# Gated delta attention and an FP4 feed-forward on one core: another order on every engine, two operations on another engine

## The chip, the core and the metric

The kernel runs on one core of a Trainium2 chip. The metric is the time of one execution on the device, in microseconds, as the median of several runs.

## The reference

Eight sequences of 1024 tokens with 256 channels pass through one pre-norm block: a gated delta-rule attention, and a feed-forward whose weights and activations are rounded to FP4 in blocks of 16.

```python
qkv = (x @ Wqkv.T).reshape(B, T, 3, H, DH)      # H = 16 heads of DH = 16
q, k, v = l2norm(qkv[:, :, 0]), l2norm(qkv[:, :, 1]), qkv[:, :, 2]
alpha, beta = sigmoid(x @ Wg.T + bg), sigmoid(x @ Wb.T + bb)
def step(S, inp):
    q_t, k_t, v_t, a_t, b_t = inp
    Sk = einsum('bhij,bhj->bhi', S, k_t)
    S = a * (S - b * Sk[..., :, None] * k_t[..., None, :]) + b * v_t[..., :, None] * k_t[..., None, :]
    return S, einsum('bhij,bhj->bhi', S, q_t)
...
x = x + attention(layernorm(x))                 # outs @ Wout.T
h = silu(fp4_linear(xn, w_gate)) * fp4_linear(xn, w_up)     # xn = layernorm(x), 704 hidden
x = x + fp4_linear(h, w_down)
```

## The kernel before

The 1024 steps are cut into 64 tiles of 16 steps by 8 sequences, 128 rows each, and every engine runs its own written list of operations (`turn(n)`), one turn for each tile, with operations of several tiles in one turn. Within a tile the recurrence is solved in closed form: a Gram matrix is built on TensorE, sent through DRAM into another layout (`store_gram`, `load_lane`), decayed and scaled, and its unit triangular 16x16 blocks are inverted in `ta` by VectorE (`fours`, `eights`, `whole`); the inverse goes through DRAM again (`store_ta`, `load_tpa`) to TensorE (`solve`, `attend`). From tile to tile the state `S` runs through `read_low/high`, `turn_rd`, `residual`, `solve`, `keep_w`, `update` and `state`. The next tile's `decayed_gram` writes into the same `ta` that `store_ta` reads, and `load_lane` stands behind `store_ta` in the one DMA-issuing list. Semaphores tie the lists together; each engine takes its own list strictly in order.

Of the kernel before, what the change touches and what calls it, by code (L numbers as in the profile page):

```python
# [6 lines left out]
I32 = mybir.dt.int32  # L7
# [48 lines left out]
def build(nc, x, w_proj, gate_bias, w_out, w_gu, w_down, out):  # L56
# [32 lines left out]
    with ExitStack() as ctx:  # L89
# [132 lines left out]
        gram_done = sem("gram_done")  # L222
# [6 lines left out]
        scales_ready = sem("scales_ready")  # L229
# [29 lines left out]
        gc_ready = sem("gc_ready")  # L259
        update_half = sem("update_half")  # L260
# [20 lines left out]
        xq_turned = sem("xq_turned")  # L281
        gu0_ready = sem("gu0_ready")
        gu1_ready = sem("gu1_ready")
# [21 lines left out]
        w_loaded = sem("w_loaded")  # L305
        gu_a_mag = sem("gu_a_mag")
        gu_a_taken = sem("gu_a_taken")
        gu_a_quantised = sem("gu_a_quantised")
        gu_b_maxed = sem("gu_b_maxed")
        gu_b_inverted = sem("gu_b_inverted")  # L310
        gu_b_scaled = sem("gu_b_scaled")
        gu_b_added = sem("gu_b_added")
        down_w_mag = sem("down_w_mag")
        down_w_quantised = sem("down_w_quantised")
        gu_w1_turned = sem("gu_w1_turned")
        gu_w1_kept = sem("gu_w1_kept")
        gu_w2_turned = sem("gu_w2_turned")
        gu_w2_kept = sem("gu_w2_kept")
        gu_w3_turned = sem("gu_w3_turned")
        gu_w3_kept = sem("gu_w3_kept")  # L320
        gu_w4_kept = sem("gu_w4_kept")
        gu_w5_turned = sem("gu_w5_turned")
        gu_w5_kept = sem("gu_w5_kept")
        gu_w6_turned = sem("gu_w6_turned")
        gu_w6_kept = sem("gu_w6_kept")
        gu_w7_turned = sem("gu_w7_turned")
        down_w0_turned = sem("down_w0_turned")
        down_w0_kept = sem("down_w0_kept")
        down_w1_turned = sem("down_w1_turned")
# [62 lines left out]
        def _(sp):  # L392
            def load_projection():
                sp.dma_start(wprojT[:], w_proj.rearrange("(c p) n -> p c n", p=P)).then_inc(wproj_loaded, 16)
                sp.dma_start(bias[:], gate_bias.broadcast_to([P, NG])).then_inc(wproj_loaded, 16)
# [5 lines left out]
            def load_gate_up_b():  # L401
                sp.dma_start(w_gu_rows[:, GU_A:GU].rearrange("p (j k) -> p j k", k=D),
                             w_gu[GU_A_ROWS:F2].rearrange("(j p) k -> p j k", p=P)).then_inc(wgb_loaded, 16)
# [4 lines left out]

            def load_out_weights():
                sp.dma_start(woutT[:], w_out.rearrange("(c p) n -> p c n", p=P)).then_inc(w_loaded, 16)  # L410
# [5 lines left out]
            def load_tpa(m):  # L416
                sp.wait_ge(ta_stored, 16 * (m + 1))
                if at_an_end(m):
                    sp.wait_ge(w_half, m)
                    sp.wait_ge(w_done, m)  # L420
# [20 lines left out]
            def load_xc(m):  # L441
                if at_an_end(m):
                    sp.wait_ge(x2_ready, m)
                sp.dma_start(xc[:], x[m]).then_inc(xc_loaded, 16)  # L444

# [5 lines left out]

            def head():
                load_xc(0)
                load_xa(0)
                load_projection()
                load_gate_up_a()
                load_xa(1)
                load_gate_up_b()
                load_down()
                load_xa(2)  # L460
                store_gram(0)
                load_out_weights()
                load_lane(0)
                load_xa(3)
                store_gram(1)
                store_ta(0)
                load_xa(4)
                load_lane(1)
                load_tpa(0)
                load_xa(5)  # L470
                store_gram(2)
                load_lane(2)
                store_ta(1)
                load_tpa(1)
                load_xa(6)
                store_gram(3)
                load_xc(1)
                store_ta(2)
                load_lane(3)
                load_tpa(2)  # L480
                store_gram(4)
                load_xc(2)
                load_lane(4)
                store_ta(3)

            def turn(n):
# [4 lines left out]
                at(n, store_ta)  # L491
                at(n - 1, load_xc)
                at(n + 1, load_lane)
# [7 lines left out]
        def _(pool):  # L501
# [46 lines left out]
            def gates(m):  # L548
                pool.wait_ge(tanh_ready, m + 1)
                nc.gpsimd.tensor_scalar(gate_ab[:].rearrange("p g o c -> p (g o c)"), half_t[:], 0.5, 0.5, ALU.mult, ALU.add).then_inc(gates_ready, 1)  # L550

            def chunk_decays(m):
                if at_an_end(m):
                    pool.wait_ge(gam_ready, m + 1)
                nc.gpsimd.tensor_tensor(gcm[:, m & 1], head_of[:], gam[:, 0, STEPS - 1:STEPS].broadcast_to([P, H]), ALU.mult).then_inc(gcm_ready, 1)
# [16 lines left out]
            def rstd_of_c(m):  # L572
                pool.wait_ge(var_c, m + 1)
                layer_norm_scale(ln_c).then_inc(rstd_c, 1)
# [4 lines left out]

            def head():  # L580
                rstd_of_a(0)
                rstd_of_a(1)
                newton_steps(0)
                gates(0)
# [3 lines left out]
                gates(1)  # L588
                pack_scales(1)
                rstd_of_a(3)  # L590
                chunk_decays(0)
                newton_steps(2)
                gates(2)
                pack_scales(2)
                rstd_of_a(4)
# [4 lines left out]
                rstd_of_a(5)  # L600
                chunk_decays(2)
                rstd_of_c(0)
                newton_steps(4)
                gates(4)
                rstd_of_a(6)
                chunk_decays(3)
                pack_scales(4)
                x_out(0)
                rstd_of_c(1)

            def turn(n):
# [13 lines left out]
        def _(act):  # L625
# [25 lines left out]
            def gu_b_magnitude():  # L651
                act.wait_ge(gu_b_scaled, 1)
                magnitude(qw_b, GU - GU_A)

            def down_w_magnitude():
                magnitude(qw_down, KC * F).then_inc(down_w_mag, 1)

# [3 lines left out]
            def keep_gate_up_1():  # L661
                act.wait_ge(gu_w1_turned, 1)
                nc.scalar.copy(wguT[:, 1, 0 * P:4 * P], FFN_BANKS[1][:, 0:4 * P]).then_inc(gu_w1_kept, 1)
# [4 lines left out]
            def keep_gate_up_2():  # L668
                act.wait_ge(gu_w2_turned, 1)
                nc.scalar.copy(wguT[:, 0, 4 * P:6 * P], FFN_BANKS[2][:, 0:2 * P]).then_inc(gu_w2_kept, 1)  # L670

            def keep_gate_up_4():
                nc.scalar.copy(wguT[:, 0, 6 * P:10 * P], FFN_BANKS[1][:, 0:4 * P]).then_inc(gu_w4_kept, 1)

            def keep_gate_up_3():
                act.wait_ge(gu_w3_turned, 1)
                nc.scalar.copy(wguT[:, 1, 4 * P:6 * P], FFN_BANKS[0][:, 0:2 * P]).then_inc(gu_w3_kept, 1)

            def keep_gate_up_7():
                act.wait_ge(gu_w7_turned, 1)  # L680
# [6 lines left out]
            def keep_gate_up_5():  # L687
                act.wait_ge(gu_w5_turned, 1)
                nc.scalar.copy(wguT[:, 1, 6 * P:10 * P], FFN_BANKS[2][:, 0:4 * P]).then_inc(gu_w5_kept, 1)

# [4 lines left out]
            def keep_down_1():  # L695
                act.wait_ge(down_w1_turned, 1)
                turned_wide(wdT[:, :, 1 * P:2 * P], FFN_BANKS[0:2]).then_inc(down_w1_kept, 1)

            def half_tanh(m):
                if at_an_end(m):  # L700
                    act.wait_ge(z_ready, m + 1)
                nc.scalar.activation(half_t[:], z[:], ACT.Tanh, scale=0.5).then_inc(tanh_ready, 1)  # L702

            def keep_gc(m):
                act.wait_ge(gc_done, m + 1)
                nc.scalar.copy(gcs[:], ps_qk[:, 0:H]).then_inc(gc_ready, 1)
# [5 lines left out]
            def keep_xqT(m):  # L712
                act.wait_ge(xq_turned, m + 1)
                nc.scalar.copy(flat(xqT[:]), ps_f2[:, 0:D])

            def keep_hqT(m):
                if at_an_end(m):
                    act.wait_ge(hq_turned, m + 1)
                turned_wide(hqT[:], FFN_BANKS).then_inc(hqT_ready, 1)

            def squares(m):
                if at_an_end(m):
                    act.wait_ge(qk_projected, m + 1)
                nc.scalar.activation(sq[:], ps_qk[:], ACT.Square).then_inc(squared, 1)

            def spread_a(m):
                act.wait_ge(xa_loaded, 16 * (m + 1))
                spread(xa[:], ln_a, junk).then_inc(var_a, 1)

            def normal_c(m):  # L730
                act.wait_ge(rstd_c, m + 1)
                nc.scalar.activation(xn_c[:], x2[:, m % X2], ACT.Identity, scale=ln_c[:, 4:5], bias=ln_c[:, 5:6]).then_inc(xn_c_ready, 1)

            def keep_w(m):
                act.wait_ge(w_done, m + 1)
                if at_an_end(m):
                    act.wait_ge(w_half, m + 1)
                nc.scalar.copy(W[:], ps_c0[:, 0:D]).then_inc(w_ready, 1)  # L738

            def keep_gram(m):  # L740
                if at_an_end(m):
                    act.wait_ge(gram_stored, 16 * m)
                    act.wait_ge(gram_half, m + 1)
                    act.wait_ge(gram_done, m + 1)
                nc.scalar.copy(gram[:], ps_c1[:]).then_inc(gram_ready, 1)
# [8 lines left out]

            def silu(m):
                act.wait_ge(gu1_ready, m + 1)
# [5 lines left out]
            def normal_a(m):  # L762
                act.wait_ge(rstd_a, m + 1)
                nc.scalar.activation(xn_a[:], xa[:], ACT.Identity, scale=ln_a[:, 4:5], bias=ln_a[:, 5:6]).then_inc(xn_a_ready, 1)

            def keep_kp(m):
                if at_an_end(m):
                    act.wait_ge(kq_turned, m + 1)
# [6 lines left out]
            def keep_raw(m):  # L775
# [1175 lines left out]
```

## Time and profile before

| | |
|---|---|
| time, median of 3 runs | 1564.7 us (1564.3 to 1571.59) |
| profiled execution: its own time, its span | 1557.99 us, 1556.2 us |
| busy share of the span: PE, DVE, ACT, POOL | 91%, 89%, 48%, 42% |
| busy time: PE, DVE, POOL | 1410.6, 1377.6, 652.3 us |
| chain that ended last, by engine | DVE 49%, DMA 18%, PE 14%, issue 10% |
| mean granted TensorE clock | 0.964 |
| turns between 300 and 1300 us | 44 |

PE is TensorE, DVE VectorE, ACT ScalarE, POOL GpSimd, SP the engine that issues the DMAs. Busy shares are averages over the span. The chain follows the last instruction back to what released each step. Consecutive instructions of DVE overlap a little, so a sum of their durations is more than the busy time.

### The profile page before, as it was taken

The numbers are of one execution on the slowest core, as the hardware profiler recorded it, in microseconds if no ns is written. First come the engines' busy times: TensorE is split into PE (matmuls) and PEld (weight loads), VectorE is DVE, ScalarE is ACT, GpSimd is POOL, SyncE is SP. The second block draws the span as 40 slices with busy tenths as digits, with TensorE's granted clock in tenths as the row PEclk, the third lists the DMA queues.
The fourth block names the chain that finished last, engine by engine and source line by source line (L and its number), as shares of the span: only waits on it lengthen the run. The fifth ranks groups of instructions, "written<-read, shape, count | busy, mean of one in ns | idle before, by whom it ended". The sixth has DMA issues, their size and how long they took to land.

```text
span 1556.2 us, 97899 instructions
## 1 busy us (share of the span) xinstructions
PE 1410.6 (91%) x44194; PEld 943.2 (61%) x44194; DVE 1377.6 (89%) x3549; ACT 751.3 (48%) x2387; POOL 652.3 (42%) x1740
## 2 busy tenths in 40 slices
PE   4689999999999999999999999998998999999886
PEld 2466666666666666566656656665665666666553
DVE  6889899999999999899989989999889999999953
ACT  4355445545544554454455454454455455444331
POOL 4543534444444444344435335344444444433210
PEclk8689999999999999999999999999999999999998
DMA  4333343243334333323433423432432432332310
GB/s 123 63 65 59 58 78 67 52 79 73 57 69 78 72 54 73 77 53 68 79 58 61 78 61 59 78 75 45 78 73 46 79 76 54 68 78 55 58 30 10
DMA packets 450818, 101.85 MB, mean 65 GB/s; under 512 B 407264, under 2 KB 433504, under 8 KB 450400
## 3 DMA queue, kind: packets, MB, share of 16 engines
q1 hardware_dynamic: 450400, 95.59, 32.3%
q8 instruction: 346, 5.67, 1.5%
q14 instruction: 72, 0.59, 0.1%
HBM read 53.59 MB, written 41.94 MB: 61 GB/s over the span
## 4 chain that ended last, share of the span: by engine, by line
DVE 49%; DMA 18%; PE 14%; issue 10%; SPq 4%; ACT 2%; POOL 2%; DVEq 0%; ACTq 0%; POOLq 0%
DMA lane<-gram_dram 16%; DVE prod L379 5%; PE ps_f L1002 4%; DVE prod L372 4%; DVE S L1635 3%; DVE mid L1331 3%; DVE ta L1337 3%; DVE qh_r L1313 3%; SPq L444 2%; DVE ta L1626 2%; DVE rd L1461 2%; DVE ta L1640 2%; DVE rg L1471 2%; DVE KQ L1523 2%; DVE ss L1518 2%
## 5 line engine op out<-in xcount | busy, mean ns | idle before, releaser
L1002 PE MATMUL ps_f<-wguT,xqT 128*128 128x512 f32 (+1 forms) x768 | 365.0, 599 | 4.5 <-ACT hqT L636 3.7
L541 POOL TENSOR_TENSOR newton<-ss,rn 128x32 f32<-128x32 f32 x192 | 61.6, 321 | 431.1 <-DVE rn L1600 414.1
L1009 PE MATMUL ps_c<-wdT,hqT 128*128 128x256 f32 (+1 forms) x768 | 214.1, 407 | 2.0 <-ACT hqT L636 1.1
L1002 PEld LDWEIGHTS ps_f<-wguT,xqT 128*128 128x128 f32 x768 | 134.1, 194 | 96.8 <-issue 69.6
L1009 PEld LDWEIGHTS ps_c<-wdT,hqT 128*128 128x128 f32 (+1 forms) x768 | 131.3, 190 | 39.6 <-issue 22.7
L969 PEld LDWEIGHTS ps_c<-R,tpa 32*32 32x32 f32 x8192 | 87.0, 107 | 96.3 <-issue 95.8
L989 PE MATMUL ps_c<-KQ,S 32*32 32x32 f32 x8192 | 100.7, 198 | 47.9 <-DVE S L1635 44.1
L785 ACT COPY oxT<-ps_c 128x256 f32<-128x256 f32 x64 | 23.8, 372 | 235.0 <-PE ps_c L943 234.8
L1078 PE MATMUL ps_qk<-wprojT,oxT 128*128 128x512 f32 x256 | 134.8, 650 | 1.8 <-issue 1.2
L969 PE MATMUL ps_c<-R,tpa 32*32 32x16 f32 x8192 | 101.7, 181 | 37.1 <-issue 26.2
L969 PEld LDWEIGHTS ps_tr<-W,tpa 32*32 32x32 f32 x8192 | 81.6, 106 | 84.3 <-issue 83.7
L989 PEld LDWEIGHTS ps_c<-KQ,S 32*32 32x32 f32 x8192 | 86.1, 109 | 75.5 <-DVE S L1635 66.8
L995 PEld LDWEIGHTS ps_c<-KQ,KP 32*32 32x32 f32 x8192 | 84.0, 107 | 64.1 <-issue 57.3
L1626 DVE TENSOR_TENSOR ta<-lane,gam 128x512 f32<-128x512 f32 x64 | 45.1, 705 | 79.1 <-DMA lane<-gram_dram 77.3
L550 POOL TENSOR_SCALAR gate_ab<-half_t 128x32 f32<-128x32 f32 x64 | 43.2, 676 | 155.7 <-ACT half_t L702 155.7
L640 ACT ACTIVATE junk_c<-x 128x256 f32<-128x256 f32 x64 | 26.7, 417 | 162.0 <-DVE x L1455 161.9
L995 PE MATMUL ps_c<-KQ,KP 32*32 32x32 f32 x8192 | 98.7, 196 | 6.7 <-ACT KP L770 5.0
L983 PEld LDWEIGHTS ps_qk<-W,ktm 32*32 32x32 f32 x8192 | 83.3, 105 | 35.2 <-issue 34.1
L559 POOL TENSOR_TENSOR xq<-qx_r,qx_scale 128x256 f32<-128x256 f32 x64 | 40.2, 628 | 144.6 <-DVE qx_r L1313 144.6
L983 PE MATMUL ps_qk<-W,ktm 32*32 32x32 f32 x8192 | 97.9, 194 | 3.1 <-issue 2.8
L379 DVE TENSOR_TENSOR prod<-ta,mid 128x64 f32<-128x64 f32 (+1 forms) x192 | 97.7, 537 | 2.1
L969 PE MATMUL ps_tr<-W,tpa 32*32 32x16 f32 x8192 | 94.3, 181 | 1.0 <-ACT W L738 0.5
(171 smaller groups left out, 3413.0 us busy)
## 6 DMA issues: line engine op xcount, KB each, us to landing
gram_dram<-gram SPq DMA_DIRECT2D x64, 256.0 KB, 3.2
lane<-gram_dram SPq DMA_DIRECT2D x64, 256.0 KB
ta_dram<-ta SPq DMA_DIRECT2D x64, 256.0 KB
tpa<-ta_dram SPq DMA_DIRECT2D x512, 32.0 KB, 2.9
xc<-in_x SPq DMA_DIRECT2D x64, 128.0 KB
xa<-in_x SPq DMA_DIRECT2D x64, 128.0 KB, 4.4
out_dram<-outb SPq DMA_DIRECT2D x64, 128.0 KB
wprojT<-in_w_proj SPq DMA_DIRECT2D x1, 800.0 KB, 4.9
```

Source lines behind the costliest of these rows:

```text
L372: return eng.tensor_tensor(prod[:, m * w ** 3:(m + 1) * w ** 3].rearrange("p (i k j) -> p i k j", i=w, k=w), cells(o, o + w, (ROW, w), (0, ...
L379: return eng.tensor_tensor(prod[:, m * w ** 3:(m + 1) * w ** 3].rearrange("p (i k j) -> p i k j", i=w, k=w), cells(o, o, (ROW, w), (0, w), ...
L541: own.step(nc.gpsimd.tensor_tensor(newton[:], ss[:], rn[:], ALU.mult))
L969: last = nc.tensor.matmul(bank[quad(r), h * DH:(h + 1) * DH], tpa[quad(r), m & 1, h % 2 * H8 + h // 2, which].rearrange("p o t -> p (o t)" ...
L983: last = nc.tensor.matmul(ps_qk[rows, cols], ktm[rows, d, pair], W[rows, pair], start=True, stop=True)
L989: last = nc.tensor.matmul(spread[rows, :, c, d], S[rows, 2 * c + d].rearrange("p o i -> p (o i)"), KQ[rows, m % 3, :, c, d], start=True, s ...
L995: last = nc.tensor.matmul(ps_c1[rows, cols], KP[rows, c, d].rearrange("p o s -> p (o s)"), KQ[rows, m % 3, :, c, d], start=True, stop=True)
L1002: last = nc.tensor.matmul(FFN_BANKS[i][:, 0:hi - lo], xqT[:, c, :], wguT[:, c, lo:hi], start=(c == 0), stop=(c == KC - 1))
L1009: last = nc.tensor.matmul(ps_c1[:, 0:D], hqT[0:w, c, :], wdT[0:w, c, :], start=(c == 0), stop=(c == FC - 1))
L1078: last = nc.tensor.matmul(ps_qk[:], oxT[:, 1, c, :], wprojT[:, c, 0:2 * D], start=(c == 0), stop=(c == KC - 1))
L1313: return nc.vector.scalar_tensor_tensor(q["r"][:, 0:n], q["m"][:, 0:n], MAG_BASE * MAGIC, q["r"][:, 0:n], ALU.add, ALU.subtract, reverse1= ...
L1626: nc.vector.tensor_tensor(by_step, lane[:, m & 1].rearrange("p s (k t) -> p s k t", k=2), gam[:, 1:STEPS + 1].unsqueeze(2).broadcast_to([P ...
```

## The change

The lists of all five engines are put into another order, in the head (the first four turns, with the weights' quantisation) and in the steady turn. Semaphores and waits follow the order. Two operations leave DVE's list for POOL's: `whole_a`, now in the form `right` instead of `right_by_k`, and `state_decayed`. Several results go to another PSUM bank (the Gram matrix to `ps_tr`, states read and state updates to `ps_c1`, `down` to `ps_f2`, the turned `o` and `xq` to `ps_c0`). `state` moves from turn n for tile n - 1 to turn n for tile n - 2, and `scaled_gram` to the turn after its `decayed_gram`.

```diff
 # GpSimd
+            def whole_a(m):
+                pool.wait_ge(eights_ready, m + 1)
+                right(nc.gpsimd, 0, 8).then_inc(whole_1, 1)
+            def state_decayed(m):
+                pool.wait_ge(gc_ready, m + 1)
+                nc.gpsimd.tensor_tensor(S_old[:].rearrange("p g o i -> p g (o i)"), S[:].rearrange("p g o i -> p g (o i)"),
+                                 over(gcs[:], 2 * DH), ALU.mult).then_inc(s_decayed, 1)
             def turn(n):
                 at(n + 1, newton_steps)
                 at(n + 1, gates)
-                at(n, chunk_decays)
                 at(n - 3, x_out)
                 at(n + 1, pack_scales)
+                at(n, chunk_decays)
+                at(n + 3, rstd_of_a)
+                at(n, whole_a)
+                at(n - 1, state_decayed)
                 at(n - 2, rstd_of_c)
-                at(n + 3, rstd_of_a)
 # VectorE
-            def whole_a(m):
-                dve.wait_ge(eights_ready, m + 1)
-                right_by_k(nc.vector, 0, 8).then_inc(whole_1, 1)
-            def state_decayed(m):
-                dve.wait_ge(gc_ready, m + 1)
-                nc.vector.tensor_tensor(S_old[:].rearrange("p g o i -> p g (o i)"), S[:].rearrange("p g o i -> p g (o i)"),
-                                 over(gcs[:], 2 * DH), ALU.mult)
...
 # DMA issues
             def turn(n):
                 at(n + 3, load_xa)
                 at(n - 1, load_tpa)
                 at(n + 1, store_gram)
                 at(n - 5, store_out)
                 at(n, store_ta)
+                at(n + 1, load_lane)
                 at(n - 1, load_xc)
-                at(n + 1, load_lane)
...
```

The steady turn of TensorE and VectorE after the change:

```python
# TensorE, turn(n); the offset is to n
down_high -5, read_low -1, project_qk +2, read_high -1, turn_o -2, turn_hq -4, turn_xq -3, attention_out -2,
gram_low +1, spread_decays -1, gate_up_1 -3, solve_high -1, gate_up_0 -3, solve_low -1, gate_up_2 -3,
attend_low -1, turn_xn_a +3, project_vg +2, attend_high -1, down_low -4, update_high -1, gram_high +2, update_low -1
# VectorE, turn(n)
x_grid -3, h_grid -4, scaled_gram 0, to_tokens 0, norm_guess +1, state -2, ones_diagonal 0, h_add -4, h_take -4,
x_add -3, fours_a 0, x_take -3, h_out -4, fours_b 0, keep_out -5, turn_rd -1, fours_c 0, fours_d 0, read_scaled -1,
to_lanes +1, keep_x2 -2, eights_a 0, residual -1, eights_b 0, eights_c 0, tokens_odd 0, eights_d 0, lanes_odd +1,
v_beta +1, turn_kq +2, whole_b 0, whole_c 0, whole_d 0, norm_sums +2, hidden -3, key_ends 0, decay_scan +1, h_max -3,
biased +2, norm_floor +2, x_max -2, outputs -1, read_scales +1, x_scale -2, h_scale -3, h_inverse -3, x_inverse -2,
decayed_gram +1
```

## Rows read from the trace of the kernel before

**Rows 1.** Busy time in one stretch: length, PE, PEld, DVE, ACT, POOL, clock, DMA, GB/s.

```profile
300.00:1300.00 1000.00, 939.31 (x30153) 631.09 (x30151) 918.47 (x2407) 505.26 (x1623) 441.72 (x1177) 0.99 0.35 67
```

**Rows 2.** Costliest groups, whole span: operation, shapes, count; busy us, mean ns; idle before.

```profile
L559 POOL TENSOR_TENSOR xq<-qx_r,qx_scale 128x256 f32<-128x256 f32 x64 | 40.2, 628 | 144.6 <-DVE qx_r L1313 144.6
...
L372 DVE TENSOR_TENSOR prod<-ta 128x512 f32<-128x512 f32 x64 | 64.7, 1011 | 0.0
...
L1485 DVE TENSOR_TENSOR S_old<-S,gcs 128x512 f32<-128x512 f32 x64 | 46.7, 730 | 0.0
...
L1626 DVE TENSOR_TENSOR ta<-lane,gam 128x512 f32<-128x512 f32 x64 | 45.1, 705 | 79.1 <-DMA lane<-gram_dram 77.3 <-DMA ta_dram<-ta 0.9 <-issue 0.3
```

**Rows 3.** Chain that ended last, 800 to 850 us: start, length, what.

```profile
838.14 0.55 SPq L439
...
838.73 0.58 SPq L444
...
839.36 4.25 DMA lane<-gram_dram
```

More of the change, by code:

```diff
@@ L588, in head @@
                 gates(1)
+                chunk_decays(0)
+                rstd_of_a(3)
                 pack_scales(1)
-                rstd_of_a(3)
-                chunk_decays(0)
+                whole_a(0)
                 newton_steps(2)
                 gates(2)
+                rstd_of_a(4)
                 pack_scales(2)
-                rstd_of_a(4)
+                whole_a(1)
+                state_decayed(0)
                 chunk_decays(1)
@@ L600, in head @@
                 rstd_of_a(5)
+                whole_a(2)
+                rstd_of_c(0)
                 chunk_decays(2)
-                rstd_of_c(0)
+                state_decayed(1)
                 newton_steps(4)
+                x_out(0)
+                rstd_of_a(6)
                 gates(4)
-                rstd_of_a(6)
                 chunk_decays(3)
                 pack_scales(4)
-                x_out(0)
+                whole_a(3)
                 rstd_of_c(1)
+                state_decayed(2)
             def turn(n):
@@ new lines, in key_decays, with h_magnitude, keep_xnT @@
+            def key_decays(m):
+                if at_an_end(m):
+                    act.wait_ge(gam_ready, m + 1)
+                for d in range(2):
+                    last = nc.scalar.activation(back[:, 2, d], gam[:, 1:STEPS + 1, STEPS - 1], ACT.Identity, scale=pmd[:, d:d + 1])
+                last.then_inc(ends_ready, 1)
+            def h_magnitude(m):
+                act.wait_ge(h_scaled, m + 1)
+                magnitude(qh, F).then_inc(h_mag, 1)
+            def keep_xnT(m):
+                if at_an_end(m):
+                    act.wait_ge(xn_a_turned, m + 1)
+                nc.scalar.copy(oxT[:, 1].rearrange("p c (b t) -> p c b t", b=B),
+                               ps_c0[:, 0:D].rearrange("p (c t b) -> p c b t", c=KC, b=B)).then_inc(xnT_ready, 1)
@@ L710, in spread_c, with masked_keys @@
                 spread(x2[:, m % X2], ln_c, junk_c).then_inc(var_c, 1)
[L712 to L738, printed above, removed]
+            def masked_keys(m):
+                for d in range(2):
+                    last = nc.scalar.activation(ktm[:, d], kt[:], ACT.Identity, scale=pm[:, d:d + 1])
+                last.then_inc(ktm_ready, 1)
             def keep_gram(m):
@@ new lines, in head @@
+                keep_oT(0)
+                spread_c(0)
+                masked_keys(1)
+                gu_b_magnitude()
+                keep_w(1)
+                keep_gram(3)
+                normal_c(0)
+                keep_kp(4)
+                decays(3)
+                keep_gc(1)
+                keep_gate_up_0()
+                keep_gate_up_2()
+                down_w_magnitude()
+                keep_gate_up_1()
+                keep_raw(4)
+                x_magnitude(0)
+                normal_a(5)
@@ L909, in head @@
-                keep_kp(5)
-            def turn(n):
-                at(n + 1, half_tanh)
+                normal_a(6)
+                keep_gc(2)
+                spread_c(1)
+                decays(4)
+                normal_c(1)
+                keep_kp(5)
+                silu(0)
+                keep_w(2)
+                half_tanh(5)
+            def turn(n):
+                at(n - 3, x_magnitude)
+                at(n + 1, keep_raw)
+                at(n, key_decays)
+                at(n - 4, h_magnitude)
+                at(n + 2, keep_xnT)
+                at(n + 2, squares)
+                at(n - 2, keep_oT)
+                at(n - 4, keep_hqT)
+                at(n - 3, keep_xqT)
+                at(n + 3, spread_a)
@@ L1239, in head @@
                 turn_gate_up_5()
                 gram_low(4)
-                turn_down_0()
+                gram_high(4)
+                turn_gate_up_3()
+                turn_gate_up_4()
+                turn_gate_up_7()
+                turn_xn_a(5)
+                read_high(2)
+                read_low(2)
+                project_qk(5)
+                turn_o(1)
+                turn_gate_up_6()
+                turn_down_0()
+                turn_down_1()
+                turn_xq(0)
+                attention_out(1)
@@ new lines, in state @@
+            def state(m):
+                dve.wait_ge(update_half, m + 1)
+                if at_an_end(m):
+                    dve.wait_ge(s_decayed, m + 1)
+                    dve.wait_ge(updated, m + 1)
+                new = ps_c1[:].rearrange("p (g o i) -> p g o i", o=2, i=DH)
+                for o in range(2):
+                    last = nc.vector.scalar_tensor_tensor(S[:, :, o], new[:, :, o], pm[:, o:o + 1], S_old[:, :, o], ALU.mult, ALU.add)
+                last.then_inc(state_ready, 1)
@@ L1479, in residual, with keep_x2, eights_a @@
+            def keep_x2(m):
+                dve.wait_ge(xc_loaded, 16 * (m + 1))
+                dve.wait_ge(y_ready, m + 1)
+                nc.vector.tensor_tensor(x2[:, m % X2], ps_f2[:, 0:D], xc[:], ALU.add).then_inc(x2_ready, 1)
+            def eights_a(m):
+                dve.wait_ge(fours_ready, m + 1)
+                right_by_k(nc.vector, 0, 4)
+                right_by_k(nc.vector, 1, 4).then_inc(eights_1, 1)
             def residual(m):
@@ L1551, in tokens_odd, with eights_d, lanes_odd, v_beta @@
                                         ALU.add).then_inc(tok_ready, 1)
+            def eights_d(m):
+                dve.wait_ge(eights_3, m + 1)
+                left_sums(0, 4)
+                left_sums(1, 4).then_inc(eights_ready, 1)
+            def lanes_odd(m):
+                if at_an_end(m):
+                    dve.wait_ge(lanes_turned, m + 1)
+                nc.vector.tensor_tensor(lanev[:], packT[:, :, 0], packT[:, :, 1], ALU.add).then_inc(lanev_ready, 1)
+            def v_beta(m):
+                if at_an_end(m):
+                    dve.wait_ge(gates_ready, m + 1)
+                    dve.wait_ge(r_ready, max(m - 1, 0))
+                nc.vector.tensor_tensor(vb[:, m & 1].rearrange("p (c o i) -> p c o i", c=H8, o=2),
+                                        ps_vg[:, 0:D].rearrange("p (c o i) -> p c o i", c=H8, o=2),
+                                        gate_ab[:, 1].rearrange("p o c -> p c o").unsqueeze(3).broadcast_to([P, H8, 2, DH]), ALU.mult).then_inc(vb_ready, 1)
+            def turn_kq(m):
+                if at_an_end(m):
+                    dve.wait_ge(squared, m + 1)
+                nc.vector.transpose(KQ[:, m % 3].rearrange("p k c d t -> p (k c d t)"), ps_qk[:]).then_inc(kq_turned, 1)
             def whole_b(m):
@@ L1624, in decayed_gram @@
                 dve.wait_ge(lane_loaded, 16 * (m + 1))
-                dve.wait_ge(gam_ready, m + 1)
+                if at_an_end(m):
+                    dve.wait_ge(gam_ready, m + 1)
                 nc.vector.tensor_tensor(by_step, lane[:, m & 1].rearrange("p s (k t) -> p s k t", k=2),
                                  gam[:, 1:STEPS + 1].unsqueeze(2).broadcast_to([P, STEPS, 2, STEPS]), ALU.mult).then_inc(gram_decayed, 1)
-            def state(m):
-                dve.wait_ge(update_half, m + 1)
-                if at_an_end(m):
-                    dve.wait_ge(updated, m + 1)
-                new = ps_qk[:].rearrange("p (g o i) -> p g o i", o=2, i=DH)
-                for o in range(2):
-                    last = nc.vector.scalar_tensor_tensor(S[:, :, o], new[:, :, o], pm[:, o:o + 1], S_old[:, :, o], ALU.mult, ALU.add)
-                last.then_inc(state_ready, 1)
@@ L1699, in head @@
                 fours_b(0)
-                biased(1)
+                fours_c(0)
+                v_beta(1)
+                fours_d(0)
                 to_tokens(0)
-                down_w_inverse()
-                tokens_odd(0)
-                key_ends(0)
-                fours_c(0)
-                fours_d(0)
                 eights_a(0)
                 eights_b(0)
-                to_lanes(1)
-                norm_sums(2)
                 eights_c(0)
                 eights_d(0)
-                lanes_odd(1)
-                whole_a(0)
-                turn_rd(0)
-                whole_b(0)
-                v_beta(1)
-                norm_floor(2)
-                whole_c(0)
+                norm_sums(2)
+                whole_b(0)
+                to_lanes(1)
+                whole_c(0)
+                tokens_odd(0)
+                whole_d(0)
+                norm_floor(2)
+                lanes_odd(1)
                 norm_guess(2)
-                whole_d(0)
+                key_ends(0)
                 turn_kq(2)
-                down_w_grid()
                 decay_scan(1)
                 biased(2)
-                read_scales(1)
-                gu_b_add()
-                to_tokens(1)
-                gu_b_take()
                 decayed_gram(1)
@@ L1742, in head @@
+                eights_c(1)
+                eights_d(1)
                 v_beta(2)
-                eights_b(1)
-                turn_kq(3)
+                to_tokens(1)
+                whole_b(1)
                 to_lanes(2)
-                eights_c(1)
+                whole_c(1)
                 norm_sums(3)
-                gu_a_scale()
-                eights_d(1)
-                whole_a(1)
                 norm_floor(3)
-                whole_b(1)
-                key_ends(1)
-                lanes_odd(2)
@@ L1755, in head @@
-                gu_a_inverse()
-                state_decayed(0)
-                whole_c(1)
-                decay_scan(2)
+                biased(3)
                 whole_d(1)
                 gu_a_grid()
-                biased(3)
+                tokens_odd(1)
+                lanes_odd(2)
+                decay_scan(2)
+                down_w_max()
                 state(0)
-                gu_b_out()
-                state_decayed(1)
-                norm_guess(3)
                 decayed_gram(2)
-                gu_a_add()
+                down_w_scale()
@@ L1768, in head @@
                 scaled_gram(2)
                 read_scales(2)
+                norm_guess(3)
+                ones_diagonal(2)
                 outputs(0)
-                ones_diagonal(2)
+                turn_kq(3)
+                fours_a(2)
+                fours_b(2)
+                fours_c(2)
+                fours_d(2)
+                gu_a_add()
+                eights_a(2)
+                eights_b(2)
+                key_ends(1)
+                gu_b_grid()
                 turn_rd(1)
-                fours_a(2)
+                eights_c(2)
@@ L1774, in head @@
                 read_scaled(1)
-                fours_b(2)
+                eights_d(2)
+                whole_b(2)
+                to_lanes(3)
+                norm_sums(4)
+                residual(1)
+                turn_kq(4)
+                keep_x2(0)
                 gu_a_take()
                 to_tokens(2)
-                residual(1)
+                tokens_odd(2)
+                down_w_inverse()
                 gu_a_out()
-                fours_c(2)
-                v_beta(3)
-                fours_d(2)
@@ L1783, in head @@
-                to_lanes(3)
-                eights_a(2)
-                lanes_odd(3)
-                eights_b(2)
-                keep_x2(0)
-                eights_c(2)
-                tokens_odd(2)
-                eights_d(2)
-                turn_kq(4)
-                whole_a(2)
-                norm_sums(4)
-                whole_b(2)
+                whole_c(2)
+                x_max(0)
+                whole_d(2)
+                lanes_odd(3)
+                gu_b_add()
+                v_beta(3)
@@ L1795, in head @@
+                gu_b_take()
+                x_scale(0)
+                down_w_grid()
+                x_inverse(0)
                 key_ends(2)
-                whole_c(2)
+                gu_b_out()
                 norm_floor(4)
-                whole_d(2)
-                x_max(0)
                 decay_scan(3)
                 outputs(1)
-                x_scale(0)
+                decayed_gram(3)
+                x_grid(0)
+                x_add(0)
+                scaled_gram(3)
+                state(1)
@@ L1803, in head @@
+                ones_diagonal(3)
+                down_w_add()
                 norm_guess(4)
[L1804 removed]
+                x_take(0)
+                down_w_take()
                 biased(4)
[L1806 to L1815 removed]
@@ L1816, in head @@
-                down_w_out()
-                scaled_gram(3)
-                ones_diagonal(3)
-                residual(2)
-                state_decayed(2)
-                fours_a(3)
-                norm_sums(5)
-                v_beta(4)
-                turn_kq(5)
-                fours_b(3)
-                to_tokens(3)
-                fours_c(3)
+                fours_a(3)
+                down_w_out()
+                turn_rd(2)
+                read_scaled(2)
+                fours_b(3)
@@ L1828, in head @@
+                residual(2)
+                v_beta(4)
+                fours_c(3)
+                read_scales(3)
                 fours_d(3)
                 eights_a(3)
+                eights_b(3)
+                eights_c(3)
+                eights_d(3)
+                keep_x2(1)
+                whole_b(3)
+                to_lanes(4)
+                lanes_odd(4)
+                to_tokens(3)
+                whole_c(3)
+                turn_kq(5)
+                whole_d(3)
+                x_max(1)
@@ L1830, in head @@
+                norm_sums(5)
+                decay_scan(4)
+                hidden(0)
+                x_scale(1)
                 tokens_odd(3)
-                x_max(1)
-                eights_b(3)
-                x_scale(1)
+                h_max(0)
                 norm_floor(5)
-                eights_c(3)
-                to_lanes(4)
-                eights_d(3)
-                lanes_odd(4)
+                key_ends(3)
                 x_inverse(1)
-                whole_a(3)
-                whole_b(3)
@@ L1842, in head @@
-                key_ends(3)
-                x_grid(1)
-                whole_c(3)
-                decay_scan(4)
-                norm_guess(5)
-                whole_d(3)
-                x_add(1)
+                decayed_gram(4)
                 outputs(2)
-                hidden(0)
-                h_max(0)
+                biased(5)
                 h_scale(0)
+                read_scales(4)
                 h_inverse(0)
-                h_grid(0)
-                state(2)
-                decayed_gram(4)
@@ L1857, in head @@
-                scaled_gram(4)
-                biased(5)
-                h_add(0)
-                ones_diagonal(4)
-                read_scales(4)
-            def turn(n):
+            def turn(n):
+                at(n - 3, x_grid)
+                at(n - 4, h_grid)
+                at(n, scaled_gram)
+                at(n, to_tokens)
+                at(n + 1, norm_guess)
+                at(n - 2, state)
+                at(n, ones_diagonal)
+                at(n - 4, h_add)
                 at(n - 4, h_take)
+                at(n - 3, x_add)
@@ L1873, in turn @@
-                at(n, to_tokens)
-                at(n - 1, read_scaled)
-                at(n, fours_d)
+                at(n, eights_a)
                 at(n - 1, residual)
-                at(n - 1, state_decayed)
-                at(n + 1, v_beta)
-                at(n, eights_a)
                 at(n, eights_b)
                 at(n, eights_c)
+                at(n, tokens_odd)
                 at(n, eights_d)
-                at(n + 2, norm_sums)
-                at(n + 2, turn_kq)
-                at(n + 1, to_lanes)
+                at(n + 1, lanes_odd)
@@ L1886, in turn @@
+                at(n + 1, v_beta)
+                at(n + 2, turn_kq)
+                at(n, whole_b)
+                at(n, whole_c)
+                at(n, whole_d)
+                at(n + 2, norm_sums)
+                at(n - 3, hidden)
+                at(n, key_ends)
+                at(n + 1, decay_scan)
+                at(n - 3, h_max)
+                at(n + 2, biased)
+                at(n + 2, norm_floor)
                 at(n - 2, x_max)
-                at(n, whole_a)
+                at(n - 1, outputs)
@@ L1888, in turn @@
+                at(n + 1, read_scales)
                 at(n - 2, x_scale)
-                at(n + 1, lanes_odd)
-                at(n, tokens_odd)
-                at(n, whole_b)
-                at(n, key_ends)
-                at(n, whole_c)
-                at(n + 2, norm_floor)
-                at(n, whole_d)
-                at(n - 3, hidden)
-                at(n - 1, outputs)
-                at(n - 3, h_max)
                 at(n - 3, h_scale)
-                at(n + 2, norm_guess)
+                at(n - 3, h_inverse)
```

962 lines of the change are left out of this document (425 added, 537 removed).

## The prediction

> In the steady part 44 turns take 1000 us, 22.7 us each. PE is busy for 21.3 us of a turn and DVE for 20.9 [rows 1], so neither alone fills it. What joins them is one ring through `ta`: `decayed_gram`, scaling and inversion on DVE, `store_ta`, then `load_lane` behind it, 0.55 + 0.58 + 4.25 = 5.4 us from `whole_d` to the next `decayed_gram` [rows 3]. DVE has about 4.4 us of other work to put into that gap, and waits 77.3 us in all for the lane [rows 2].
>
> The change takes `whole_a` and `state_decayed` off DVE, 1.01 + 0.73 us with a small overlap, about 1.6 us a turn [rows 2]: DVE falls to 19.3 us. By the new list some 5.1 us of DVE work lie between `whole_d` and `decayed_gram`, so the ring needs about 14.2 + 5.4, say 19.6 us, and `whole_a` on POOL (an estimate of 1.2 us, twice the 0.63 us of the 256-wide product [rows 2]) is mostly covered by `lanes_odd`, `v_beta` and `turn_kq`, up to 0.5 us open. That leaves PE as the bound: 21.3 us of unchanged work, and I add 0.7 us for waits on `state`, `xq` and `hidden`. So 22.0 us instead of 22.7, about 0.75 us over some 60 turns, 45 us. Head and tail I take as even. The time is 1520 us.
>
> The strongest way to the other side: POOL's list is serial, and `pack_scales`, `x_out` and `whole_a` now all stand behind `newton_steps`, which starts only at `norm_guess`, early in DVE's turn. With POOL at 10.0 us a turn now and about 2.5 us more, `to_lanes`, `turn_xq` and `whole_b` each may wait about half a microsecond; if they add 1.3 us to the turn instead of hiding, it ends at 1590 us.
>
> Predicted: 1520 us, range 1482 to 1567. Faster by over 0.5%: 0.73; within 0.5%: 0.10; slower by over 0.5%: 0.17.

## The result and the profile after

The kernel after takes 1627.6 us (median of 4 runs, 1622.13 to 1632.61) beside 1567.33 us for the kernel before in the same runs: a ratio of 1.0382, 95% interval 1.0337 to 1.0427. It is slower by 3.8%. Ratios are of fast runs alone; the median of the kernel with `gram_high` out of the run, below, counts two slow runs of ten too, so its ratio is a little less than the quotient of the medians.

| | before | after |
|---|---|---|
| profiled execution: time, span | 1557.99, 1556.2 us | 1632.61, 1630.9 us |
| busy time PE, DVE, POOL | 1410.6, 1377.6, 652.3 us | 1448.4, 1311.2, 800.3 us |
| mean granted TensorE clock | 0.964 | 0.920 |
| length of a turn, between 300 and 1300 us | 22.91 us | 24.31 us |
| PE busy, PE idle in a turn | 21.52, 1.39 us | 22.19, 2.12 us |

A turn is measured here from the first to the last `decay_scan` of the stretch (before: 42 turns in 962.2 us, after: 40 in 972.4). Busy time in the same stretch of the kernel after, with the columns of [rows 1]:

```profile
300.00:1300.00 1000.00, 912.87 (x28358) 593.00 (x28357) 820.63 (x2176) 476.03 (x1520) 511.11 (x1193) 0.94 0.33 64
```

The mean clock over the stretch has gone from 0.99 to 0.94. The clock's two levels are 1.2 and 2.4 GHz, so a mean of 0.94 means about 120 us of 1000 at the lower one (by the clock's own records 130 us; before 27 us).

The groups that answer to [rows 2], whole span of the kernel after: the two operations that moved to POOL (L355, L573), `decayed_gram` (L1652), and what DVE now waits for.

```profile
L355 POOL TENSOR_TENSOR prod<-ta 128x512 f32<-128x512 f32 x64 | 72.5, 1133 | 19.6 <-DVE ta L1332 19.6
...
L573 POOL TENSOR_TENSOR S_old<-S,gcs 128x512 f32<-128x512 f32 x64 | 68.7, 1074 | 8.7 <-ACT gcs L755 8.7
...
L1326 DVE TENSOR_REDUCE mid<-prod 128x64 f32<-128x512 f32 x64 | 43.9, 686 | 36.3 <-POOL prod L355 34.2
...
L1508 DVE STREAM_TRANSPOSE packT<-pack 128x160 f32<-128x160 f32 x64 | 21.9, 342 | 33.0 <-POOL pack L558 33.0
...
L1490 DVE STREAM_TRANSPOSE rd<-ps_c 128x512 f32<-128x512 f32 x64 | 45.8, 716 | 99.6 <-PE ps_c L980 99.6
...
L1652 DVE TENSOR_TENSOR ta<-lane,gam 128x512 f32<-128x512 f32 x64 | 43.1, 673 | 23.4 <-DMA lane<-gram_dram 20.6 <-issue 1.9 <-DMA ta_dram<-ta 0.5
```

The wait for the lane has fallen from 77.3 to 20.6 us, so the ring through `ta` no longer sets the turn. DVE's largest wait is now 99.6 us for PE. The chain that ended last, whole span, says the same: before it was DVE 49%, DMA 18%, PE 14%; after it is

```profile
PE 72%; issue 8%; DVE 8%; POOL 6%; DMA 4%; ACT 2%; SPq 0%; DVEq 0%; ACTq 0%; POOLq 0%
```

Two turns that follow each other in the kernel after, from one transpose of the read states to the next (columns of [rows 1]):

```profile
799.70:821.80 22.10, 20.93 (x691) 13.81 (x692) 19.79 (x53) 11.54 (x37) 9.78 (x20) 1.00 0.37 70
821.80:849.40 27.60, 23.94 (x690) 14.93 (x690) 20.50 (x53) 11.74 (x37) 15.36 (x38) 0.88 0.29 56
```

One takes 22.1 us at the full clock, the other 27.6 us with the same work. The chain in the second (start, length, what) shows where the time goes, with one row of the first ahead of it; it takes the place of [rows 3]:

```profile
819.20 1.91 PE ps_qk L1057 x4
...
834.84 1.08 PE ps_f L1000 x5
835.91 0.67 PE ps_c L974 x49
836.58 1.33 issue
837.91 0.18 PE ps_c L974
838.09 0.54 PE ps_tr L986 x48
838.63 0.55 PE ps_c L974 x33
839.18 2.20 issue
841.38 0.18 PE ps_c L974
841.56 2.27 PE ps_f L1000 x6
843.83 1.00 PE ps_c L980 x64
844.84 3.71 PE ps_qk L1057 x4
```

L974 is `update_high` and `update_low`, L986 in this stretch `gram_high`, L980 the read of the states, L1000 the down projection, L1057 `project_qk`. "issue" is time in which PE waited for nothing that the profile shows. Both gaps stand inside a block of 64 small matmuls, between instructions that have no semaphore to wait for. After the second, of 2.2 us, `project_qk` takes 3.71 us; a turn earlier at the full clock it took 1.91 (the first row).

### The profile page after: what moved, and what is told of

Read it like the earlier page. It is cut to its first block, busy times and chain, and to the rows that moved or that the text cites. A ratio compares the mean times of both kernels' runs of the same rounds, so it can differ in the third digit from the quotient of the medians.

```text
span 1630.9 us, 97804 instructions
## 1 busy us (share of the span) xinstructions
PE 1448.4 (89%) x44194; PEld 941.9 (58%) x44194; DVE 1311.2 (80%) x3421; ACT 755.6 (46%) x2387; POOL 800.3 (49%) x1868
## 3 DMA queue, kind: packets, MB, share of 16 engines
q8 instruction: 346, 5.67, 1.4%
## 4 chain that ended last, share of the span: by engine, by line
PE 72%; issue 8%; DVE 8%; POOL 6%; DMA 4%; ACT 2%; SPq 0%; DVEq 0%; ACTq 0%; POOLq 0%
PE ps_f L993 18%; PE ps_f L1000 11%; PE ps_qk L1057 8%; PE ps_c L980 5%; PE ps_c L960 4%; PE ps_tr L986 4%; PE ps_c L974 4%; PE ps_tr L960 4%; PE ps_c L934 3%; PE ps_f L1087 3%; PE ps_vg L1145 3%; DMA lane<-gram_dram 3%; PE ps_f L941 2%; PE ps_c L1097 1%; DMA gram_dram<-gram 1%
## 5 line engine op out<-in xcount | busy, mean ns | idle before, releaser
L1000 PE MATMUL ps_f<-wdT,hqT 128*128 128x256 f32 (+1 forms) x768 | 242.3, 447 | 10.8 <-issue 8.6
L734 ACT ACTIVATE sq<-ps_qk 128x512 f32<-128x512 f32 x64 | 38.2, 598 | 346.6 <-PE ps_qk L1057 346.6
L1000 PEld LDWEIGHTS ps_f<-wdT,hqT 128*128 128x128 f32 (+1 forms) x768 | 143.4, 208 | 60.7 <-issue 39.0
L1057 PE MATMUL ps_qk<-wprojT,oxT 128*128 128x512 f32 x256 | 170.9, 803 | 0.0
L974 PE MATMUL ps_c<-W,ktm 32*32 32x32 f32 x8192 | 105.6, 196 | 70.9 <-issue 67.3
L980 PEld LDWEIGHTS ps_c<-KQ,S 32*32 32x32 f32 x8192 | 96.4, 119 | 107.7 <-issue 104.0
L974 PEld LDWEIGHTS ps_c<-W,ktm 32*32 32x32 f32 x8192 | 88.8, 107 | 91.5 <-issue 88.2
L960 PEld LDWEIGHTS ps_c<-R,tpa 32*32 32x32 f32 x8192 | 80.9, 105 | 95.4 <-issue 95.4
L986 PE MATMUL ps_tr<-KQ,KP 32*32 32x32 f32 x8192 | 102.4, 195 | 37.1 <-issue 28.8
L980 PE MATMUL ps_c<-KQ,S 32*32 32x32 f32 x8192 | 114.1, 207 | 21.5 <-issue 19.9
L1490 DVE STREAM_TRANSPOSE rd<-ps_c 128x512 f32<-128x512 f32 x64 | 45.8, 716 | 99.6 <-PE ps_c L980 99.6
L986 PEld LDWEIGHTS ps_tr<-KQ,KP 32*32 32x32 f32 x8192 | 87.2, 106 | 63.0 <-issue 62.3
L1326 DVE TENSOR_REDUCE mid<-prod 128x32 f32<-128x128 f32 (+1 forms) x128 | 61.7, 482 | 36.4 <-POOL prod L355 34.2
L1057 PEld LDWEIGHTS ps_qk<-wprojT,oxT 128*128 128x128 f32 x256 | 57.5, 248 | 50.8 <-issue 47.3
```

Source lines behind the costliest of these rows:

```text
L960: last = nc.tensor.matmul(bank[quad(r), h * DH:(h + 1) * DH], tpa[quad(r), m & 1, h % 2 * H8 + h // 2, which].rearrange("p o t -> p (o t)" ...
L974: last = nc.tensor.matmul(ps_c1[rows, cols], ktm[rows, d, pair], W[rows, pair], start=True, stop=True)
L980: last = nc.tensor.matmul(spread[rows, :, c, d], S[rows, 2 * c + d].rearrange("p o i -> p (o i)"), KQ[rows, m % 3, :, c, d], start=True, s ...
L986: last = nc.tensor.matmul(ps_tr[rows, cols], KP[rows, c, d].rearrange("p o s -> p (o s)"), KQ[rows, m % 3, :, c, d], start=True, stop=True)
L1000: last = nc.tensor.matmul(ps_f2[:, 0:D], hqT[0:w, c, :], wdT[0:w, c, :], start=(c == 0), stop=(c == FC - 1))
L1057: last = nc.tensor.matmul(ps_qk[:], oxT[:, 1, c, :], wprojT[:, c, 0:2 * D], start=(c == 0), stop=(c == KC - 1))
```

## The experiments

Theory A: the new order puts three blocks of 64 small 32x32 matmuls back to back (`update_high`, `gram_high`, `update_low`). A block holds 128 instructions, 64 loads of weights and 64 matmuls, and runs in about 0.66 us at the full clock; three in a row use instructions up faster than they arrive, PE stands still for about 2 us, and the clock falls. Rivals: B, POOL's longer list holds up the turn; C, the state is handed on too late, as `gram_high` stands inside its update; D, a ring through the Gram matrix and POOL sets the turn.

**`gram_high` out of the run.**

```diff
 # TensorE, turn(n) of the kernel after
                 at(n - 5, down_high)
+                if n > 4:
+                    at(n + 1, gram_high)
                 at(n - 1, read_low)
...
                 at(n - 1, update_high)
-                at(n + 2, gram_high)
                 at(n - 1, update_low)
```

> The kernel after, with one block of TensorE's list moved: `gram_high` no longer stands between `update_high` and `update_low` but after the next `down_high`, so that only two blocks of 64 small matmuls run back to back there. Theory A (a run of three such blocks uses up TensorE's instructions faster than they are fetched; the gap of 2 us inside the blocks is followed by some us at half clock): the issue time in front of the small matmuls between 300 and 1300 us falls from about 80 us to under 40, half-clock time from 130 us to under 60, and the time from 1628 to 1545 us (1520 to 1575). Theory B (GpSimd's longer list holds up the turn): the time stays within 1% of the kernel after, 1612 to 1644 us.

Measured: 1589.21 us beside 1575.9 for the kernel before, ratio 1.007 (1.0035 to 1.0105). By the ratios this takes back 3.1 of the 3.8%. The median itself lies 14 us above the range named for A, on a chip on which the kernel before is slower too. Over 300 to 1300 us the clock is back at 0.99 (17 us at the lower level instead of 130), and gaps over 1.5 us went from 25 to 5. The sum of all gaps over 0.1 us fell little, from 87 to 79 us: many short ones are left. The issue time in front of the small matmuls fell from 75 to 57 us, not below 40 as expected. What went away is the long gaps and the half clock behind them.

```profile
300.00:1300.00 1000.00, 920.87 (x29939) 604.65 (x29938) 861.50 (x2298) 503.93 (x1598) 545.34 (x1248) 0.99 0.35 67
```

**Control: `gram_high` last, run of three kept.**

```diff
                 at(n - 1, update_high)
-                at(n + 2, gram_high)
                 at(n - 1, update_low)
+                at(n + 2, gram_high)
```

> A control: the kernel after, with `gram_high` moved behind `update_low`, so that the three blocks of small matmuls still stand in one run, in another order, and the state's update is complete one block (0.7 us) earlier. Theory A (run of three blocks starves TensorE): gaps, half-clock time and time as in the kernel after, 1612 to 1644 us. Theory C (the turn waits for the state, which the block in between puts off by 0.7 us): faster by up to 0.7 us in each of 64 turns, about 1585 us. Theory B (GpSimd): no change.

Measured: 1635.28 us, ratio 1.0386 (1.0331 to 1.0442), as the kernel after, with 140 us at the lower level and 26 gaps over 1.5 us. C falls: the state was complete one block earlier, and nothing was gained. The two groups of small matmuls between 300 and 1300 us, first in the kernel after, then in the control (idle just before them last):

```profile
L974 PE MATMUL ps_c<-W,ktm 32*32 32x32 f32 x5248 | 68.0, 196 | 46.5 <-issue 46.5
L986 PE MATMUL ps_tr<-KQ,KP 32*32 32x32 f32 x5248 | 65.6, 194 | 19.4 <-issue 19.4
```

```profile
L986 PE MATMUL ps_tr<-KQ,KP 32*32 32x32 f32 x5184 | 67.1, 195 | 48.5 <-issue 48.5
L974 PE MATMUL ps_c<-W,ktm 32*32 32x32 f32 x5248 | 57.8, 194 | 20.6 <-issue 20.5
```

The larger wait goes to whichever block comes last in the run.

**The two operations back on VectorE.**

```diff
 # GpSimd
-                at(n, whole_a)
-                at(n - 1, state_decayed)
 # VectorE (whole_a again by right_by_k)
                 at(n, eights_d)
+                at(n, whole_a)
...
                 at(n + 2, turn_kq)
+                at(n - 1, state_decayed)
```

> The kernel after, with `whole_a` and `state_decayed` back on VectorE (whole_a in its form of before, at its place in the list; state_decayed behind turn_kq) and off GpSimd; all else of the new order stays. Theory A: TensorE still sets the turn and still starves, 1612 to 1645 us. Theory B (GpSimd's list, now 2.2 us a turn shorter, or its sharing with VectorE set the turn): back towards the kernel before, 1565 to 1595 us.

Measured: 1664.71 us, ratio 1.0553 (1.0486 to 1.062): not faster but slower than the kernel after, and above A's range too. B falls; the move to POOL does not cost the 3.8%. The half clock rose to 154 us and the gaps over 1.5 us from 25 to 36, so the run still starves, and more than before; why more, this run does not show:

```profile
300.00:1300.00 1000.00, 906.23 (x27804) 588.03 (x27792) 860.16 (x2217) 468.82 (x1500) 416.00 (x1089) 0.92 0.32 62
```

**A run of three in the kernel before.**

```diff
 # TensorE, turn(n) of the kernel before; biased waits for project_vg in every turn
                 at(n - 3, gate_up_2)
-                at(n - 1, attend_high)
                 at(n - 4, down_low)
+                at(n - 1, attend_high)
                 at(n - 1, update_high)
+                at(n - 1, update_low)
                 at(n + 2, project_vg)
...
-                at(n - 1, update_low)
```

> The kernel before, with a run of three blocks made: in TensorE's turn `down_low` goes ahead of `attend_high`, and `update_low` directly behind `update_high`, so that attend_high, update_high and update_low stand in one run of 192 small matmuls; `biased` waits for `project_vg` in every turn. Theory A: gaps of about 2 us appear inside the run, half-clock time between 300 and 1300 us rises from 31 us to over 80, and the time from 1567 to 1600 us (1580 to 1630). Theories B and C: no slower, 1550 to 1570 us, since the state is ready earlier.

Measured: 1641.9 us, ratio 1.0427 (1.0367 to 1.0486), more than A named. The half clock between 300 and 1300 us rose from 27 to 109 us. The group of updates in that stretch, before and with the run of three:

```profile
L983 PE MATMUL ps_qk<-W,ktm 32*32 32x32 f32 x5504 | 65.0, 194 | 0.0
```

```profile
L983 PE MATMUL ps_qk<-W,ktm 32*32 32x32 f32 x5271 | 65.9, 196 | 42.2 <-issue 42.1
```

And one such turn of the changed kernel, in its chain:

```profile
807.84 1.29 PE ps_c L1009 x6
809.14 0.62 PE ps_tr L969 x52
809.76 1.31 PE ps_qk L983 x66
811.07 2.61 issue
813.68 0.33 PE ps_qk L983 x7
...
817.08 2.73 PE ps_c L1009 x6
```

Ahead of the run `down_low` (the first L1009) takes 1.29 us; behind the gap `down_high`, with as many matmuls, takes 2.73. The run is thus enough to make the old order slow as well, with the old PSUM banks and with both operations on VectorE.

**`gram_high` apart, and the Gram matrix copied earlier; the earlier copy alone.** With the run broken, the chain of that kernel goes round `decayed_gram`, POOL's `newton`, `keep_x2`, `spread_c`, `masked_keys`, `keep_gram`, the store and the load in 22.7 us. Two kernels took `keep_gram` ahead of the others, with the run broken and with it kept.

```diff
 # ScalarE, turn(n); keep_gram's own two waits in every turn
+                at(n + 1, keep_gram)
                 at(n - 1, keep_gc)
                 at(n - 2, spread_c)
                 at(n - 1, masked_keys)
-                at(n + 1, keep_gram)
```

> The kernel with `gram_high` apart, and in ScalarE's turn `keep_gram` ahead of `keep_gc`, `spread_c` and `masked_keys` (with its own waits on the Gram matrix and on the store in every turn). Theory D (once TensorE no longer starves, a new ring of 22.7 us sets the turn: decayed_gram, norm_guess, newton and pack on GpSimd, to_lanes, keep_x2, spread_c, masked_keys, keep_gram, store and load of the Gram matrix): the ring loses the 2 us of spread_c and masked_keys, and the time falls from 1589 to about 1555 us (1535 to 1572). Against D (TensorE alone sets the turn now): no change, 1580 to 1598 us.

> The kernel after with the same move of `keep_gram` alone, the run of three blocks left as it is. Theory A (the run of three starves TensorE and brings half clock): half-clock time between 300 and 1300 us stays over 100 us and the time at 1615 to 1640 us. If the ring through the Gram matrix and GpSimd is what cost the time: under 1600 us.

Measured: 1568.91 us with the run broken, ratio 1.0055 (1.0033 to 1.0078), not distinct from 1.007. The time lies in the range named for D, but on a chip on which the kernel before took 1559.2 us; the fall of some 2% that D named is not in the ratio. And 1643.78 us were measured with the run kept, ratio 1.0543 (1.05 to 1.0587), with 127 us of half clock, a little over the range and slower than without the move, for a reason that stays open. D, as stated, falls: the ring was taken apart and the turn stayed (23.09 us, then 23.04). In the chain of the kernel with both moves another ring of the same length stands, from one `turn_xq` to the next:

```profile
819.08 0.24 PE ps_c L933 x2
...
826.24 1.50 PE ps_f L992 x4
...
827.76 0.56 DVE hid L1583
...
832.12 0.69 DVE ta L1652
...
834.74 0.07 DVE rn L1434
...
834.88 0.26 POOL newton L533
...
840.59 1.03 POOL xq L547
841.62 0.14 issue
841.75 0.41 PE ps_c L933 x2
```

From 819.08 to 841.75 are 22.7 us, of which 6.7 pass on POOL from the first `newton` to the end of `xq`. No run took this ring apart.

**The load of the inverse out of the run's way.** In the kernel after, nearly every 2 us gap ends 1.3 to 1.5 us after a 16 KB transfer of instructions has landed, and in the 2.5 us before that transfer starts the DMA engines are mostly 71 to 99% busy with `load_tpa`.

```diff
 # DMA issues, load_tpa(m) of the kernel after
                 sp.wait_ge(w_half, m)
+                if m > 4:
+                    sp.wait_ge(update_half, m)
```

> The kernel after, with the load of the inverse (`load_tpa`, 8 transfers of 32 KB in small packets) held back in each turn until `update_low` of the tile before is done, so that it no longer runs beside the run of three blocks of small matmuls; TensorE's list is as in the kernel after. If the run of three alone starves TensorE (A): gaps of about 2 us and half-clock time stay (over 100 us between 300 and 1300 us), 1612 to 1650 us. If it takes the run and this traffic together, the traffic putting off the instruction transfers (A'): the gaps fall to about 1.3 us, half-clock time under 60 us, and the time to 1560 to 1595 us. In either case the load still lands some 5 us before `solve_high`, so a rise over 1650 us would mean that it came too late.

Measured: 1608.66 us, ratio 1.0246 (1.0201 to 1.0292). The DMA engines are now mostly 37 to 66% busy before those transfers, and yet there are 25 gaps over 1.5 us as before, with 99 us of half clock; time and half clock lie a little under what A named (1612 and 100 us), and far from A'. The traffic is not needed for the gaps. Without it beside the run 1.4 of the 3.8% go away, so it seems to add to their price; how, this run does not separate. One of its gaps, without the load beside it, and `down_high` (L1002) a turn ahead at the full clock and behind the gap:

```profile
808.74 1.69 PE ps_f L1002 x6
...
828.42 0.65 PE ps_c L976 x48
829.07 0.56 PE ps_tr L988 x33
829.63 0.55 PE ps_c L976 x33
830.18 2.35 issue
832.53 0.21 PE ps_c L976
832.74 3.15 PE ps_f L1002 x6
```

## Why the prediction was wrong

The main cause of the 3.8% is the order of TensorE's own list: three blocks of 64 small matmuls in one run, with nothing long between them. In them TensorE runs out of instructions for about 2 us, and then mostly works at half clock for 3 to 10 us. With one of the three blocks moved behind the next long matmuls, and nothing else changed, the kernel took 1.007 times the kernel before instead of 1.0382. With such a run made in the kernel before, which has the old order on all other engines (but for one wait) and the old PSUM banks, that one took 1.0427 times its time.

- *The ring through `ta` (inversion on VectorE, store of the inverse, load of the next Gram matrix) bounds the old turn, and the change loosens it.* Right. VectorE's wait for the lane fell from 77.3 to 20.6 us, and VectorE waits for TensorE instead.
- *VectorE's turn falls by 1.6 us, to 19.3.* Right in direction, too large: the busy time fell by 66.4 us over 64 turns, 1.04 us each, to 20.0 us a turn. The two operations last 1.74 us by their own durations; where the other 0.7 us went was not taken apart (neighbours on VectorE overlap, and of those that stayed some last longer and some shorter than before).
- *`whole_a` takes about 1.2 us on GpSimd, and leaves up to 0.5 us uncovered.* It took 1.13 us, and VectorE waited 34.2 us for it, 0.53 us a turn.
- *TensorE becomes the bound, "21.3 us of unchanged work, and I add 0.7 us for waits".* This is the step that failed. TensorE did become the bound (72% of the chain), but a turn holds 22.19 us of busy time and 2.12 us of idle time, 24.3 us instead of 22.0. Against the turn before, 0.67 us of the 1.40 us are the same matmuls taking longer, and 0.73 us are idle time. (The old turn was itself mis-sized: the stretch from 300 to 1300 us holds 43.6 turns and not 44, so that a turn was 22.9 us with 21.5 us of TensorE's work, and the 0.7 us for waits were less than the 1.39 us that TensorE already stood idle.) The prediction took TensorE's busy time as a sum that the order of its list cannot change, and looked only for waits on other engines. The new list was there to read: the three blocks stand together in it, while the old list had put `project_vg` and two transposes between its updates.
- *The other side: GpSimd's serial list holds up `to_lanes`, `turn_xq` and `whole_b`, and the time ends at 1590.* (By its own terms, 1.3 us over some 60 turns on top of 1520, that is 1598.) The waits exist (33.0 us for `pack`, 34.2 us for `whole_a`), but they are not the cause: with both operations back on VectorE the kernel took 1.0553 times the kernel before, more than with them on GpSimd. With the run of three gone and the Gram matrix copied earlier, a ring of 22.7 us through `newton` and `xq` stands in the chain; this would fit that the turn stayed at 23.0 us and none of the expected gain came, but the ring was seen, not tested.

How the price comes about: a block of 64 matmuls lasts about 0.66 us at the full clock, and no semaphore stands inside it. In the chain of the kernel after a gap of 2.20 us stands inside `update_low`; behind it `project_qk` takes 3.71 us instead of 1.91. Each of the 21 stretches at the lower clock (1.2 of 2.4 GHz) between 300 and 1300 us follows such a gap, 20 of them one of 1.9 us or more; four of the 25 gaps over 1.5 us are followed by none. Together the stretches are 130 us, against 27 before. With the run broken a turn takes 23.09 us, 1.22 us less: 0.93 us of that is shorter busy time of TensorE for the same matmuls, 0.29 us idle time. So the larger part of the price is the clock behind the gaps, and not the gaps.

The Trainium skill, page "TensorE: Matmul & The Clock Gate", section "HAM oscillation — how this bites in real kernels", tells of a kernel in which a wait in every round lets the clock drop, so that each round starts at half rate; the trace here agrees in that a gap stands in front of each of the 21 stretches at the lower clock, with a wait for instructions in place of one for data.

That the gaps are waits for instructions is shown by counts in the trace. It has 346 instruction transfers of 16 KB each, 5.67 MB, for 88,684 recorded instructions of TensorE (weight loads, matmuls and semaphore operations), which is 256 for each transfer. Numbered in order of time, the instructions at which the 25 gaps over 1.5 us end all leave the same remainder, 193, when divided by 256, and each gap ends 1.2 to 1.6 us after a transfer has landed. Of the 87.1 us that TensorE stands idle between 300 and 1300 us, 80.9 us lie at these places.

The counts also show why three blocks are too many. In that stretch no two of the transfers start less than 3.28 us apart. A run of three blocks is 384 instructions, so all 256 ahead of such a place can lie in it. Then they take only 1.27 to 1.31 us, and the rest of 3.3 us, 2.0 us, is about the gap: this happened 23 times, and 21 of the 25 gaps stand there. At the 144 of 221 places where the 256 instructions took 3.5 us or more, TensorE stood idle for 0.26 us in all. With one block moved out of the run the quickest 256 took 2.48 us, which leaves shorter gaps.

The Trainium skill, page "Runtime: NRT & Kernel Launch", section "Instruction fetch mechanics", says that an engine streams its instructions in 16 KiB blocks of 256, fetching the next while it runs the present one, and that the cost at a boundary is mostly hidden. The block size and the 256 agree with the trace. The hiding does not hold in a run of short matmuls: between 300 and 1300 us the two groups of the run stood idle for 46.5 and 19.4 us.

What stays open: how much of the remaining 0.7% is the ring through GpSimd, and how much the 58 us of idle time that with the run broken still lie at every 256th instruction (26 us in the kernel before); and why holding the load of the inverse (`load_tpa`) back from the run took the ratio from 1.038 to 1.025 while as many long gaps stayed.

## What to carry to other kernels

Read the order of TensorE's list for runs of short matmuls: two blocks of 64 together, with long matmuls behind them, left 5 gaps over 1.5 us in 1000 us here, three left 25. In the profile such gaps stand as "issue" inside a line that has no wait; TensorE's instructions, counted up to the end of each gap, tell whether it stands at every 256th. Busy time of TensorE is a sum at one clock; before it is called a bound that a new order cannot move, look for gaps of about 2 us, since the long matmuls behind them took up to twice as long here. And when a change loosens the ring that sets the turn, look for the next ring of nearly the same length: here one of 22.7 us stood in the chain, where the old turn was 22.9.

## What the runs showed of the hardware that was not expected

- A run of 192 small matmuls (about 0.66 us for each 64) starves TensorE of instructions: between 300 and 1300 us the kernel with it has 25 gaps over 1.5 us, every one at the same place in 256 of TensorE's instructions. Their transfers, 16 KB each, started no less than 3.28 us apart, and 256 instructions in the run took 1.3 us. With the load of the inverse beside the run 23 of them lasted 1.9 us or more, with it held back 17.
- Stretches of 3.4 to 10.2 us at the lower clock stood behind single gaps of about 2 us. `down_high` took 1.69 us at the full clock and 3.15 us behind such a gap; a block of 64 small matmuls went only from 0.68 to 1.00 us.
- Moving two operations of 1.01 and 0.73 us from VectorE to GpSimd (the first in another form) took 1.04 us a turn off VectorE's busy time, and cost GpSimd 1.13 and 1.07 us.
